# A flag that moves by a small DMA and VectorE in place of a 1x1 matmul, and another order at the start, in a graph attention kernel

## The chip, the cores and the metric

The kernel runs on 1 core of one Trainium2 chip. The metric is the device time in microseconds of one execution. The engines are named as the profile names them: PE is TensorE (matmul), PEld its weight load, DVE is VectorE, ACT is ScalarE, POOL is GpSimd, SP is SyncE, which issues the DMAs here.

## What is computed

One graph attention layer on 32 graphs of 512 nodes with 1024 features, a residual and a layer norm. Cut to what matters:

```python
Wh = matmul(h, W)                             # h: (32, 512, 1024), W: (1024, 1024)
e = leaky_relu(Wh1 + Wh2, 0.2)                # per node and head: Wh times a, both halves
att = softmax(where(adj == 0, NEG_INF, e))    # over the neighbours
att = att * adj
h_prime = matmul(att, Wh)                     # 16 heads of 64 features
x = layernorm(h + elu(h_prime))
```

Since e depends on the row alone, the softmax of a row is a scale per row and head, and h_prime is adj times Wh, then scaled.

## The kernel before

A batch is one graph. Its 512 nodes are T = 4 tiles of 128 rows. Matmuls run on float32r operands that are split into a high and a low part: W_high and W_low, xT_high and xT_low, Wh_high and Wh_low. Per tile t the products x W fill two PSUM banks, h = 0 and h = 1 of 512 columns (L229 to L231): K = 8 steps of three matmuls each. ACT copies a bank to Wh_high (L357), DVE subtracts to get Wh_low (L424), multiplies by a_sum (L428) and sums each head (L433). After the four tiles PE aggregates (L247, L249): for each output tile and half, four pairs of matmuls of adjT with Wh_high and Wh_low. adjT is split as well; its low part adjT_low is needed only if some row of adj is wide, with a sum of squares over 4096 squared. So the program carries a flag per batch. ACT squares each adj tile and sums the rows (L351), DVE counts in each partition the tiles whose row is over the bound, into wide_rows, one number per partition (L526), and PE sums the 128 numbers by a 1x1 matmul with a tile of ones, in the middle of the last product, at k = 2 of h = 1 (L281). ACT copies the sum to wide_count as an integer (L363). PE waits for wide_count at k = 7 (L284), and after the product its sequencer loads it into a register (L288) and branches (L289) between two forms of the aggregation, with adjT_low and without.

Every engine has its own program in a fixed order, and semaphores tie them. SP's queue holds the loads and stores in the order of the code: per tile xT of two tiles ahead, x, adjT and adj of the next batch, and one store of the batch before (L197 to L214). DVE's order in tile t = 3: the residual of the batch before (L408), the x split (L400), the neighbour count (L507), the adjT split (L512), the wide rows (L526), the first half's split (L424, L428), the exponents of the softmax (L450 to L457), the residual sum and mean of the batch before (L414, L418), the scales (L465 to L475), then the second half's split.

Batch 0 and batch 31 are written out; a loop runs over the other 30, two in a turn, so it has two copies of a batch. Ahead of batch 0 W is loaded in 8 pieces through the four z tiles and split by ACT (L333) and DVE (L493); the first product runs beside it, piece by piece. SP loads the second xT tile behind the W pieces (L187), and then the first adj tiles and the broadcast of a (L190). DVE sums the two halves of a (L499) behind the W splits and ahead of the second x split.

Of the kernel before, what the change touches and what calls it, by code (L numbers as in the profile page):

```python
# [5 lines left out]
P = 128  # L6
BANK = 512
# [14 lines left out]
def gat_layer(nc, x, xT, adj, adjT_rows, W, a, out):  # L22
    B, N, D = x.shape
    H = a.shape[1]
    F = D // H
# [14 lines left out]
    with ExitStack() as ctx:  # L40
# [27 lines left out]
        ones = sb("ones", [P, 1])  # L68
# [35 lines left out]
        wide_ps = psum("wide_ps", [P, BANK])  # L104
# [21 lines left out]
        wide_summed = sem("wide_summed")  # L126
# [37 lines left out]
        def _(sp):  # L164
# [17 lines left out]
            for k in range(T):  # L182
                sp.dma_start(z[:, k, :], W_rows[:, k, :]).then_inc(W_loaded[k], 16)
            for k in range(T, K):
                sp.wait_ge(W_low_ready, k - T + 1)
                sp.dma_start(z[:, k - T, :], W_rows[:, k, :]).then_inc(W_loaded[k - T], 16)
            load_xT(1, 1)  # L187
# [8 lines left out]
            def batch(b, first, last):  # L196
                for t in range(T):  # L197
                    n = T * b + t
                    if t < 2 or not last:
                        sp.wait_ge(xT_low_ready, n + 1)  # L200
                        load_xT(n + 2, t)
                    if not first:
                        sp.wait_ge(residual_ready, n - T + 1)
                    load_x(n, t)
                    if not last:
                        sp.wait_ge(adjT_low_ready, n + 1)
                        load_adjT(n + T, t)
                        sp.wait_ge(cnt_ready, n + 1)
                        sp.wait_ge(adj_sq_ready, n + 1)
                        load_adj(n + T, t)  # L210
                    if not first and t > 0:
                        store(n - T - 1, t - 1)
                if not first:
                    store(T * b - 1, T - 1)  # L214
# [8 lines left out]
        def _(pe):  # L223
# [40 lines left out]
            pe.wait_ge(const_ready, 6)  # L264

            def batch(b, first, last):

                for t in range(T):
# [5 lines left out]
                    for h in range(HALVES):  # L274
                        if not first or t >= 2:
                            pe.wait_ge(Wh_a_ready, 2 * n + h - 3)
                        for k in range(K):
                            if t == T - 1 and h == 1 and k == 2:

                                pe.wait_ge(wide_ready, b + 1)  # L280
                                nc.tensor.matmul(wide_ps[0:1, 0:1], wide_rows[:], ones[:],  # L281
                                                 start=True, stop=True).then_inc(wide_summed, 1)
# [14 lines left out]
        def _(act):  # L297
# [33 lines left out]
            for k in range(K):  # L331
                act.wait_ge(W_loaded[k % T], 16 * (k // T + 1))
                nc.scalar.activation(W_high[:, k, :], z[:, k % T, :], ACT.Copy).then_inc(W_high_ready, 1)  # L333
                if k == 0:
                    split_x(0, 0, 0, True)

            def batch(b, first, last):
                for t in range(T):
# [3 lines left out]
                    if t < T - 1 or not last:  # L342
                        split_x(b, n + 1, t + 1, first and t == 0)
# [11 lines left out]
                    for h in range(HALVES):  # L355
# [5 lines left out]
                        if h == 0 and t == T - 1:  # L361
                            act.wait_ge(wide_summed, b + 1)
                            nc.scalar.activation(wide_count[:], wide_ps[0:1, 0:1], ACT.Copy)\  # L363
                                .then_inc(wide_count_ready, 1)
# [32 lines left out]
        def _(dve):  # L397
# [23 lines left out]
            def split_Wh(n, t, h, start):  # L421
# [4 lines left out]
                if h == 0 and not start:  # L426
                    dve.wait_ge(head_sum_ready, n)
                nc.vector.tensor_tensor(Wh_a[:, cols], Wh_ps[2 * (t % 2) + h][:], a_sum[:, cols],  # L428
# [62 lines left out]
            for k in range(K):  # L491
# [3 lines left out]
                if k == 0:  # L495
                    split_x(0, 0)
            dve.wait_ge(a_loaded, 16)
            a_parts = elu_neg[:].rearrange("p q (h s f) -> p (q h) s f", s=2, f=F)
            nc.vector.tensor_tensor(a_sum[:].rearrange("p (h f) -> p h f", f=F), a_parts[:, :, 0, :],  # L499
                                    a_parts[:, :, 1, :], ALU.add).then_inc(a_sum_ready, 1)  # L500
            dve.wait_ge(a_sum_ready, 1)
# [13 lines left out]
            def batch(b, first, last):  # L515
                for t in range(T):
# [3 lines left out]
                    if t < T - 1 or not last:  # L520
# [12 lines left out]
                    if t == T - 1:  # L533
                        scales(b, 0, first)
# [32 lines left out]
        def _(pool):  # L567
            for const, value in ((half_power, -0.5), (nodes, float(N)), (inverse_D, 1.0 / D), (eps, EPS),
                                 (neg_inf, NEG_INF), (ones, 1.0)):
                pool.memset(const[:], value).then_inc(const_ready, 1)  # L570
            pool.wait_ge(const_ready, 6)
# [62 lines left out]
```

## Time and profile before

| | us |
|---|---|
| median of 3 runs (1904.41 to 1908.32) | 1906.15 |
| the profiled execution's own time | 1905.46 |
| its span in the profile | 1903.7 |
| PE busy (matmul) | 1875.3 |
| DVE busy | 1396.4 |
| ACT busy | 1005.1 |
| POOL busy | 296.6 |

The profile page gives one execution. Busy times are shares of the span, 99% for PE. The engine that sets the end is read from the chain of work that ended last, not from the busy times alone. Matmul rows are longer than the distance between matmuls, as they overlap; the distance of their starts is what counts. A row with a q behind the engine's name is of that engine's sequencer.

### The profile page before, as it was taken

What the parts mean: (1) busy time and instruction counts of PE and PEld (TensorE: products, weight loads), DVE (VectorE), ACT (ScalarE), POOL (GpSimd) and SP (SyncE); (2) the same over time, 40 slices, a digit from 0 to 9 for tenths busy, and PEclk for the clock granted to TensorE, in tenths of its full rate; (3) what the DMA queues carried; (4) which work ended last, traced back from release to release, by engine and by line L of the source; (5) the groups of instructions that cost most, each with busy time, mean ns of one, the idle gap of its engine ahead of it and who ended that gap; (6) DMA issues with size and microseconds to landing.
All of it is one profiled execution on the core that took longest, in us unless ns stands there. A gap on an engine that the chain in (4) does not pass through costs nothing.

```text
span 1903.7 us, 28079 instructions
## 1 busy us (share of the span) xinstructions
PE 1875.3 (99%) x8256; PEld 1540.7 (81%) x8256; DVE 1396.4 (73%) x2697; ACT 1005.1 (53%) x1513; POOL 296.6 (16%) x1034
## 2 busy tenths in 40 slices
PE   7999999999999999999999999999999999999996
PEld 6888888888888888888888888888888888888885
DVE  5677767777777777777777777777777767777776
ACT  4346554455544465544555445554446554455546
POOL 0011111111111111111111111111111111111112
PEclk9999999999999999999999999999999999999998
DMA  7344443344433444334444444443344443344422
GB/s 282 94 155 146 154 143 132 132 143 159 145 134 129 155 159 152 133 130 148 143 154 143 132 132 148 164 141 132 132 159 149 154 137 132 139 143 154 143 100 100
DMA packets 93477, 273.99 MB, mean 144 GB/s; under 512 B 10384, under 2 KB 10384, under 8 KB 93328
## 3 DMA queue, kind: packets, MB, share of 16 engines
q1 hardware_dynamic: 93456, 273.72, 42.6%
q8 instruction: 12, 0.20, 0.0%
q14 instruction: 9, 0.07, 0.0%
HBM read 206.57 MB, written 67.11 MB: 144 GB/s over the span
## 4 chain that ended last, share of the span: by engine, by line
PE 98%; DMA 1%; DVE 0%; ACT 0%; POOL 0%; SPq 0%; issue 0%; POOLq 0%; DVEq 0%
PE Wh_ps L229 25%; PE Wh_ps L231 24%; PE Wh_ps L230 24%; PE hp_ps L249 12%; PE hp_ps L247 12%; DMA elu_neg<-in_a 0%; PE wide_ps L281 0%; DVE W_low L493 0%; DMA z<-in_W 0%; POOL rstd L596 0%; POOL var_eps L594 0%; ACT z L316 0%; DVE xT_low L400 0%; DVE a_sum L499 0%; ACT a_sum L322 0%
## 5 line engine op out<-in xcount | busy, mean ns | idle before, releaser
L229 PE MATMUL Wh_ps<-W_high,xT_high 128*128 128x512 f32 x2048 | 802.8, 392 | 11.5 <-DVE xT_low L400 11.5
L230 PE MATMUL Wh_ps<-W_low,xT_high 128*128 128x512 f32 x2048 | 798.5, 390 | 0.0
L231 PE MATMUL Wh_ps<-W_high,xT_low 128*128 128x512 f32 x2048 | 798.4, 390 | 0.0
L229 PEld LDWEIGHTS Wh_ps<-W_high,xT_high 128*128 128x128 f32 x2048 | 385.4, 188 | 92.1 <-issue 8.8
L231 PEld LDWEIGHTS Wh_ps<-W_high,xT_low 128*128 128x128 f32 x2048 | 385.4, 188 | 80.9
L230 PEld LDWEIGHTS Wh_ps<-W_low,xT_high 128*128 128x128 f32 x2048 | 385.6, 188 | 79.1
L424 DVE TENSOR_TENSOR Wh_low<-Wh_ps,Wh_high 128x512 fp32r<-128x512 f32 x256 | 176.4, 689 | 305.7 <-ACT Wh_high L357 303.7
L249 PE MATMUL hp_ps<-Wh_low,adjT 128*128 128x512 f32 x1024 | 398.5, 389 | 0.1
L247 PE MATMUL hp_ps<-Wh_high,adjT 128*128 128x512 f32 x1024 | 398.3, 389 | 0.0
L357 ACT ACTIVATE Wh_high<-Wh_ps 128x512 fp32r<-128x512 f32 x256 | 150.9, 589 | 264.2 <-PE Wh_ps L231 264.2
L485 DVE TENSOR_TENSOR z<-hp_ps,att_scale 128x512 f32<-128x512 f32 x256 | 177.1, 692 | 151.8 <-PE hp_ps L249 147.6
L322 ACT ACTIVATE elu_neg<-z,minus_mean 128x1024 f32<-128x1024 f32 x126 | 144.8, 1149 | 261.8 <-DVE minus_mean L418 261.8
L580 POOL TENSOR_TENSOR cnt<-nodes,cnt 128x1 f32<-128x1 f32 x128 | 73.3, 572 | 1014.4 <-DVE nonzero L507 1014.4
L249 PEld LDWEIGHTS hp_ps<-Wh_low,adjT 128*128 128x128 f32 x1024 | 192.2, 188 | 40.4 <-issue 0.5
L247 PEld LDWEIGHTS hp_ps<-Wh_high,adjT 128*128 128x128 f32 x1024 | 192.2, 188 | 39.9
L316 ACT ACTIVATE z<-z,shift,rstd 128x1024 f32<-128x1024 f32 x128 | 158.2, 1236 | 47.4 <-POOL shift L599 47.4
L428 DVE TENSOR_TENSOR Wh_a<-Wh_ps,a_sum 128x512 f32<-128x512 f32 x256 | 174.2, 681 | 0.0
L433 DVE TENSOR_REDUCE head_sum<-Wh_a 128x16 f32<-128x1024 f32 x128 | 155.9, 1218 | 3.3
L400 DVE TENSOR_TENSOR xT_low<-xT_tile,xT_high 128x1024 fp32r<-128x1024 f32 x128 | 155.9, 1218 | 0.0
L414 DVE SCALAR_TENSOR_TENSOR z<-z,elu_neg 128x1024 f32<-128x1024 f32 x126 | 153.3, 1216 | 0.0
L408 DVE SCALAR_TENSOR_TENSOR elu_neg<-elu_neg,x_tile 128x1024 f32<-128x1024 f32 x126 | 153.2, 1216 | 0.0
L347 ACT ACTIVATE adjT<-adjT_tile 128x512 fp32r<-128x512 int32 x128 | 79.2, 618 | 125.8 <-PE hp_ps L249 125.8
(63 smaller groups left out, 1187.4 us busy)
## 6 DMA issues: line engine op xcount, KB each, us to landing
xT_tile<-in_xT SPq DMA_DIRECT2D x128, 512.0 KB, 4.8
x_tile<-in_x SPq DMA_DIRECT2D x128, 512.0 KB, 3.3
out<-z SPq DMA_DIRECT2D x128, 512.0 KB, 3.9
adjT_tile<-in_adjT SPq DMA_DIRECT2D x128, 256.0 KB, 2.6
adj_tile<-in_adj SPq DMA_DIRECT2D x128, 256.0 KB, 2.8
z<-in_W SPq DMA_DIRECT2D x8, 512.0 KB, 4.9
elu_neg<-in_a SPq DMA_DIRECT2D x1, 1024.0 KB, 8.8
```

The source lines that it names most:

```text
L229: nc.tensor.matmul(bank[:], high, W_high[:, k, cols], start=(k == 0), stop=False)
L230: nc.tensor.matmul(bank[:], high, W_low[:, k, cols], start=False, stop=False)
L231: return nc.tensor.matmul(bank[:], low, W_high[:, k, cols], start=False, stop=(k == K - 1))
L247: nc.tensor.matmul(hp_ps[h][:], weights, Wh_high[:, j, cols], start=(j == 0 and part is adjT), stop=False)
L249: done = nc.tensor.matmul(hp_ps[h][:], weights, Wh_low[:, j, cols], start=False, stop=(j == T - 1 and part is adj_parts[-1]))
L316: nc.scalar.activation(z[:, t, :], z[:, t, :], ACT.Identity, bias=shift[:, t:t + 1], scale=rstd[:, t:t + 1]).then_inc(norm_ready, 1)
L400: nc.vector.tensor_tensor(xT_low[:, t % 2, :, :], xT_tile[:, t % 2, :, :], xT_high[:, t % 2, :, :].bitcast(F32), ALU.subtract).then_inc(xT ...
L414: nc.vector.scalar_tensor_tensor(z[:, t, :], z[:, t, :], 0.0, place[t], ALU.max, ALU.add, accum_out=row_sum[:, t:t + 1]).then_inc(y_ready, 1)
L424: nc.vector.tensor_tensor(Wh_low[:, t, cols], Wh_ps[2 * (t % 2) + h][:], Wh_high[:, t, cols].bitcast(F32), ALU.subtract).then_inc(Wh_low_r ...
L428: nc.vector.tensor_tensor(Wh_a[:, cols], Wh_ps[2 * (t % 2) + h][:], a_sum[:, cols], ALU.mult).then_inc(Wh_a_ready, 1)
L433: nc.vector.tensor_reduce(head_sum[:, t, :], Wh_a[:].rearrange("p (h f) -> p h f", f=F), AX.X, ALU.add).then_inc(head_sum_ready, 1)
L485: nc.vector.tensor_tensor(z[:, t, h * BANK:(h + 1) * BANK].rearrange("p (a f) -> p a f", f=F), hp_ps[h][:].rearrange("p (a f) -> p a f", f=F),
```

## The change

Three things are done. The 1x1 matmul, its PSUM bank, the ones and the ACT copy go; in their place SP moves the 128 numbers of wide_rows by a DMA into one row of one partition, wide_line, and DVE takes the maximum of that row into wide_count, ahead of the scales. The second x tile is loaded ahead of the last four pieces of W and split on ACT and DVE behind the fifth piece. The sum of a is made on DVE in batch 0, behind the first split of Wh.

```diff
@@ SP @@
             for k in range(T):
                 sp.dma_start(z[:, k, :], W_rows[:, k, :]).then_inc(W_loaded[k], 16)
+            load_xT(1, 1)
             for k in range(T, K):
                 sp.wait_ge(W_low_ready, k - T + 1)
                 sp.dma_start(z[:, k - T, :], W_rows[:, k, :]).then_inc(W_loaded[k - T], 16)
-            load_xT(1, 1)
...
                         load_adj(n + T, t)
+                    if t == T - 1:
+                        sp.wait_ge(wide_ready, b + 1)
+                        sp.dma_start(wide_line[:], wide_rows[:]).then_inc(wide_moved, 16)
                     if not first and t > 0:
                         store(n - T - 1, t - 1)
@@ PE @@
-            pe.wait_ge(const_ready, 6)
...
                         for k in range(K):
-                            if t == T - 1 and h == 1 and k == 2:
-
-                                pe.wait_ge(wide_ready, b + 1)
-                                nc.tensor.matmul(wide_ps[0:1, 0:1], wide_rows[:], ones[:],
-                                                 start=True, stop=True).then_inc(wide_summed, 1)
                             if t == T - 1 and h == 1 and k == K - 1:
                                 pe.wait_ge(wide_count_ready, b + 1)
                             done = product(t, k, h)
@@ ACT @@
                 if k == 0:
                     split_x(0, 0, 0, True)
+                if k == T:
+                    split_x(0, 1, 1, True)
...
                         if h == 0 and t == T - 1:
-                            act.wait_ge(wide_summed, b + 1)
-                            nc.scalar.activation(wide_count[:], wide_ps[0:1, 0:1], ACT.Copy)\
-                                .then_inc(wide_count_ready, 1)
                             softmax_exp(b, 0)
@@ DVE @@
+                if start:
+                    sum_a()
+                    dve.wait_ge(a_sum_ready, 1)
                 nc.vector.tensor_tensor(Wh_a[:, cols], Wh_ps[2 * (t % 2) + h][:], a_sum[:, cols],
                                         ALU.mult).then_inc(Wh_a_ready, 1)
...
                 if k == 0:
                     split_x(0, 0)
-            dve.wait_ge(a_loaded, 16)
-            a_parts = elu_neg[:].rearrange("p q (h s f) -> p (q h) s f", s=2, f=F)
-            nc.vector.tensor_tensor(a_sum[:].rearrange("p (h f) -> p h f", f=F), a_parts[:, :, 0, :],
-                                    a_parts[:, :, 1, :], ALU.add).then_inc(a_sum_ready, 1)
-            dve.wait_ge(a_sum_ready, 1)
+                if k == T:
+                    split_x(1, 1)
...
                     if not first:
                         residual_sum(n - T, t)
                     if t == T - 1:
+                        dve.wait_ge(wide_moved, 16 * (b + 1))
+                        nc.vector.tensor_reduce(wide_count[:], wide_line[:], AX.X, ALU.max).then_inc(wide_count_ready, 1)
                         scales(b, 0, first)
```

The order of instructions on DVE at the start, before and then after (W_low is a weight piece's low part, xT_low an x tile's; the second xT_low is the second tile's):

```order
L493 TENSOR_TENSOR W_low<-z,W_high 128x1024 [waits W_high_ready]
L400 TENSOR_TENSOR xT_low<-xT_tile,xT_high 128x1024 [waits xT_high_ready]
L493 TENSOR_TENSOR W_low<-z,W_high 128x1024 [waits W_high_ready] x7
L499 TENSOR_TENSOR a_sum<-elu_neg 128x1024 [waits a_loaded]
L400 TENSOR_TENSOR xT_low<-xT_tile,xT_high 128x1024 [waits xT_high_ready,a_sum_ready]
```

```order
L490 TENSOR_TENSOR W_low<-z,W_high 128x1024 [waits W_high_ready]
L394 TENSOR_TENSOR xT_low<-xT_tile,xT_high 128x1024 [waits xT_high_ready]
L490 TENSOR_TENSOR W_low<-z,W_high 128x1024 [waits W_high_ready] x4
L394 TENSOR_TENSOR xT_low<-xT_tile,xT_high 128x1024 [waits xT_high_ready]
L490 TENSOR_TENSOR W_low<-z,W_high 128x1024 [waits W_high_ready] x3
L507 TENSOR_SCALAR nonzero,cnt<-adj_tile 128x512 [waits adj_loaded0]
L512 TENSOR_TENSOR adjT_low<-adjT_tile,adjT 128x512 [waits adjT_ready]
L418 TENSOR_TENSOR Wh_low<-Wh_ps,Wh_high 128x512 [waits Wh_high_ready]
L500 TENSOR_TENSOR a_sum<-elu_neg 128x1024 [waits a_loaded]
```

The second tile's xT_low moved ahead of the last three pieces, and a_sum behind the first Wh_low.

DVE in the last tile of a loop batch, before and then after (the residual sum of the batch before, its mean, then the scales, which begin with mass):

```order
L457 TENSOR_SCALAR expo<-expo 128x96 [waits softmax_step]
L414 SCALAR_TENSOR_TENSOR z,row_sum<-z,elu_neg 128x1024 [waits residual_ready]
L418 TENSOR_SCALAR minus_mean<-row_sum 128x1 [waits y_ready]
L464 REGISTER_ALU
L465 TENSOR_TENSOR mass<-prob,cnt 128x3x16 [waits prob_ready]
L467 TENSOR_TENSOR mass<-prob,cnt 128x3x16
```

```order
L454 TENSOR_SCALAR expo<-expo 128x96 [waits softmax_step]
L408 SCALAR_TENSOR_TENSOR z,row_sum<-z,elu_neg 128x1024 [waits residual_ready]
L412 TENSOR_SCALAR minus_mean<-row_sum 128x1 [waits y_ready]
L535 TENSOR_REDUCE wide_count<-wide_line 1x1 [waits wide_moved]
L461 REGISTER_ALU
L462 TENSOR_TENSOR mass<-prob,cnt 128x3x16 [waits prob_ready]
L464 TENSOR_TENSOR mass<-prob,cnt 128x3x16
```

The reduce that writes wide_count stands between the mean and the scales.

PE at the end of the last product, after the change (the rows are the same before, under other line numbers; before, the 1x1 matmul stood 15 matmuls ahead of the row that waits for wide_count_ready):

```order
L232 MATMUL Wh_ps<-W_low,xT_high 128x512
L233 MATMUL Wh_ps<-W_high,xT_low 128x512
L231 MATMUL Wh_ps<-W_high,xT_high 128x512 [waits wide_count_ready]
L232 MATMUL Wh_ps<-W_low,xT_high 128x512
L233 MATMUL Wh_ps<-W_high,xT_low 128x512
L283 TENSOR_LOAD wide_count
L283 ISA x2
L284 COMPARE_AND_BRANCH
L249 MATMUL hp_ps<-Wh_high,adjT 128x512 [waits Wh_low_ready,adjT_low_ready]
```

Nothing moved in these rows but the source of the flag that the third one waits for.

## Rows read from the trace of the kernel before

**Rows 1.** The page: the span, and the chain of work that ended last, by engine
```profile
span 1903.7 us, 28079 instructions
...
PE 98%; DMA 1%; DVE 0%; ACT 0%; POOL 0%; SPq 0%; issue 0%; POOLq 0%; DVEq 0%
```

**Rows 2.** Waits of PE over the whole span: total us, times, longest us
```profile
PE Wh_ps L229 <- DVE xT_low L400: 11.5, 2, 8.8
```

**Rows 3.** Timeline of PE, 22 to 29.5 us: start, us, engine, line, operation, [idle before]
```profile
22.46 0.39 PE L231 MATMUL Wh_ps<-W_high,xT_low 128*128 128x512 f32 x1
25.54 0.80 PE L229 MATMUL Wh_ps<-W_high,xT_high 128*128 128x512 f32 x1 [2.70 <-DVE xT_low L400]
...
28.64 0.39 PE L230 MATMUL Wh_ps<-W_low,xT_high 128*128 128x512 f32 x1
```

**Rows 4.** Timeline of DVE at the second x tile
```profile
23.00 1.23 DVE L499 TENSOR_TENSOR a_sum<-elu_neg 128x1024 f32<-128x1024 f32 x1 [2.84 <-DMA elu_neg<-in_a]
24.26 1.23 DVE L400 TENSOR_TENSOR xT_low<-xT_tile,xT_high 128x1024 fp32r<-128x1024 f32 x1
```

**Rows 5.** Table by stretches: us, busy by engine, granted clock, DMA share, GB/s
```profile
25.60:28.50 2.90, 2.90 (x7) 2.32 (x8) 2.90 (x7) 0.18 (x1) 1.08 (x4) 0.50 0.99 363
```

**Rows 6.** Timeline of ScalarE, last two weight pieces
```profile
15.79 1.06 ACT L333 ACTIVATE W_high<-z 128x1024 fp32r<-128x1024 f32 x1 [1.43 <-DMA z<-in_W]
17.85 1.06 ACT L333 ACTIVATE W_high<-z 128x1024 fp32r<-128x1024 f32 x1 [1.00 <-DMA z<-in_W]
```

**Rows 7.** Timeline of PE, one batch of the loop, last product and start of aggregation
```profile
231.08 0.39 PE L231 MATMUL Wh_ps<-W_high,xT_low 128*128 128x512 f32 x1
231.48 0.19 PE L281 MATMUL wide_ps<-ones,wide_rows 128*1 128x1 f32 x2
231.60 0.50 PE L229 MATMUL Wh_ps<-W_high,xT_high 128*128 128x512 f32 x1
231.94 0.39 PE L230 MATMUL Wh_ps<-W_low,xT_high 128*128 128x512 f32 x1
...
235.14 0.39 PE L229 MATMUL Wh_ps<-W_high,xT_high 128*128 128x512 f32 x1
...
235.82 0.39 PE L247 MATMUL hp_ps<-Wh_high,adjT 128*128 128x512 f32 x1
```

**Rows 8.** Timeline of ScalarE, same batch
```profile
231.71 0.16 ACT L363 ACTIVATE wide_count<-wide_ps 1x1 int32<-1x1 f32 x1 [0.68 <-PE wide_ps L281]
```

**Rows 9.** Timeline of DVE, same batch
```profile
235.01 0.15 DVE L418 TENSOR_SCALAR minus_mean<-row_sum 128x1 f32<-128x1 f32 x1
235.10 0.21 DVE L465 TENSOR_TENSOR mass<-prob,cnt 128x48 f32<-128x48 f32 x1
```

**Rows 10.** One line's instructions, L433: count, ns min/median/max, first and last start
```profile
L433 DVE TENSOR_REDUCE head_sum<-Wh_a x128: 1209/1220/1222, 29.1 to 1877.3; 128x16 f32<-128x1024 f32 x128
```

**Rows 11.** Timeline of SP's queue, same batch
```profile
232.03 0.33 SPq L172 DMA_DIRECT2D adj_tile<-in_adj  x1
232.55 0.36 SPq L179 DMA_DIRECT2D out<-z  x1
```

**Rows 12.** Landing of single DMAs: adj at 232.03, store at 232.55, all stores
```profile
DMA to landing us min/median/max: 2.9/2.9/2.9
...
DMA to landing us min/median/max: 3.7/3.7/3.7
...
DMA to landing us min/median/max: 2.6/3.9/5.4
```

**Rows 13.** PE's sequencer: flag load, branch in this batch and at 174.1, next step
```profile
L288 PEldq TENSOR_LOAD <-wide_count x32: 298/300/622, 56.1 to 1868.9; - x32
...
L289 PEldq COMPARE_BRANCH  x1: 212/212/212, 232.6 to 232.6; - x1
...
L289 PEldq COMPARE_BRANCH  x1: 2350/2350/2350, 174.1 to 174.1; - x1
...
L244 PEldq ALU_OP  x8: 32/32/32, 232.9 to 234.9; - x8
```

More of the change, by code:

```diff
@@ L67, in gat_layer @@
         wide_count = sb("wide_count", [1, 1], I32)
-        ones = sb("ones", [P, 1])
+        wide_line = sb("wide_line", [1, P])
         z = sb("z", [P, T, D])
@@ L103, in gat_layer @@
         hp_ps = [psum(f"hp_ps{h}", [P, BANK]) for h in range(2)]
-        wide_ps = psum("wide_ps", [P, BANK])
         W_loaded = [sem(f"W_loaded{i}") for i in range(T)]
@@ L125, in gat_layer @@
         wide_ready = sem("wide_ready")
-        wide_summed = sem("wide_summed")
+        wide_moved = sem("wide_moved")
         wide_count_ready = sem("wide_count_ready")
@@ L341, in batch @@
                         exp_z(n - T, t)
-                    if t < T - 1 or not last:
-                        split_x(b, n + 1, t + 1, first and t == 0)
+                    if (t < T - 1 or not last) and not (first and t == 0):
+                        split_x(b, n + 1, t + 1)
                     act.wait_ge(adjT_loaded[t], 16 * (b + 1))
@@ L496, in _, with sum_a @@
                     split_x(0, 0)
-            dve.wait_ge(a_loaded, 16)
-            a_parts = elu_neg[:].rearrange("p q (h s f) -> p (q h) s f", s=2, f=F)
-            nc.vector.tensor_tensor(a_sum[:].rearrange("p (h f) -> p h f", f=F), a_parts[:, :, 0, :],
-                                    a_parts[:, :, 1, :], ALU.add).then_inc(a_sum_ready, 1)
-            dve.wait_ge(a_sum_ready, 1)
+                if k == T:
+                    split_x(1, 1)
+            def sum_a():
+                dve.wait_ge(a_loaded, 16)
+                a_parts = elu_neg[:].rearrange("p q (h s f) -> p (q h) s f", s=2, f=F)
+                nc.vector.tensor_tensor(a_sum[:].rearrange("p (h f) -> p h f", f=F), a_parts[:, :, 0, :],
+                                        a_parts[:, :, 1, :], ALU.add).then_inc(a_sum_ready, 1)
             def count_neighbours(b, n, t, start):
@@ L519, in batch @@
                         add_x(n - T, b - 1, t)
-                    if t < T - 1 or not last:
+                    if (t < T - 1 or not last) and not (first and t == 0):
                         split_x(n + 1, t + 1)
@@ L568, in _ @@
             for const, value in ((half_power, -0.5), (nodes, float(N)), (inverse_D, 1.0 / D), (eps, EPS),
-                                 (neg_inf, NEG_INF), (ones, 1.0)):
+                                 (neg_inf, NEG_INF)):
                 pool.memset(const[:], value).then_inc(const_ready, 1)
-            pool.wait_ge(const_ready, 6)
+            pool.wait_ge(const_ready, 5)
             def row_bounds(n, t, start):
```

## The prediction

> **What bounds the kernel now.** I read the page first. The span is 1903.7 us, and the chain of work that ended last is 98% TensorE (PE) [rows 1], so a change is worth what it does to the gaps between PE's matmuls. The list of PE's waits has one line: 11.5 us in two waits, both for xT_low (L400), the longer 8.8 us [rows 2]. That one is the start of the kernel, before the first weights are there; the other, 2.7 us, stands before the second x tile. The list does not hold a third loss, which only PE's timeline shows: around the 1x1 matmul of each batch the matmuls stand apart by more than their usual 0.227 us. I then read one batch of the loop closely, the one whose 1x1 matmul is at 231.48 us (the other 29 of the loop have the same pattern), with DVE's, SP's and the PE sequencer's rows beside it.
>
> **Part 1: the x tile and a_sum in the first batch.** The last matmul of the first product starts at 22.46, so the next was due at 22.69; it came at 25.54 [rows 3], 2.85 us late. It waited for xT_low, which stood on DVE behind the sum of a (23.00 to 24.26) [rows 4], and that sum waited for its broadcast load. After the idle time the granted clock was 0.50, the lower level of 1.2 GHz, from 25.6 to 28.5 us [rows 5]: the 7 steps from 25.54 to 28.64 took 3.10 us in place of 7 x 0.227 = 1.59, another 1.51 us. The new order puts xT_low ahead of the last three weight splits on DVE and the sum of a behind the first Wh_low. Removed: 2.85 + 1.51 = 4.36 us.
>
> What it costs: the x tile's load (512 KB) goes onto SP's queue ahead of the last four weight loads of the same size. ScalarE takes the last two weight pieces as they land, at 15.79 and 17.85, 2.06 us apart [rows 6]. PE takes up the eighth piece at 21.3 (five steps before 22.46); its W_low is ready at about 20.2, one ScalarE and one DVE instruction (1.06 and 1.23 us) behind the landing. So about 1.1 us of a delay is covered; a whole piece's 2.06 us would cost 0.9, none costs nothing. I take 0.3: the moved instructions of ScalarE and DVE, of the same length, fall into the time in which both wait for weights. After that the sum of a, later on DVE, is wanted for the third tile's product only, 10 us later. Sum of part 1: -4.1 us, between -3.5 and -4.4.
>
> **Part 2: what leaves PE in each batch.** Without the 1x1 matmul the matmul that now starts at 231.94 would start two steps after 231.08, at 231.53 [rows 7]: -0.41 us in each of 30 loop batches. The ScalarE copy that goes with it (0.16 us) stands in idle time; removing it is worth nothing. The removed memset is at the start of GpSimd, beside the first loads: nothing.
>
> **Part 3: where the flag comes from now.** PE's wait for the flag still stands before the last group of three matmuls (k = 7 of the second half). Before, the flag was written at 231.71 + 0.16 = 231.87 [rows 8], 3.3 us ahead of that group at 235.14. Now it is the result of a reduce on DVE that stands in order behind the residual sum and the mean. That place is where L465 starts today, 235.10 [rows 9]; DVE works without a break from 231 on, so the reduce cannot come earlier. Its price: L433 takes 1.22 us for 1024 elements [rows 10] and L465 0.21 for 48; the straight line between them gives 0.28 us for 128. With the data there in time the flag is written at 235.38.
>
> Whether the data are there: the transfer takes the place on SP's queue of the store that now starts at 232.55, behind the adj load issued at 232.03 [rows 11]. The trace has no such small transfer. Its neighbours on the queue landed at 232.03 + 2.9 = 234.9 and 232.55 + 3.7 = 236.3 [rows 12]; it moves 512 bytes, the store 512 KB. Bounds: 234.9, which is before DVE's place and costs nothing, and 236.3. I take 235.3, nearer to the first: it has next to nothing to move of its own. Flag then at 235.6, bounds 235.4 and 236.6. DVE's wait delays what is queued behind it, the scales (L465 to L475) and the split of the second half; that split waits for PE's product anyway, and PE needs it only 14 matmuls (3.2 us) into the aggregation, so I add nothing.
>
> **Part 4: what PE loses.** Without the 1x1 matmul the group k = 7 is due at 235.14 - 0.41 = 234.73 and starts at 235.65: 0.9 us of waiting. That is not all. Behind those three matmuls PE's sequencer loads the flag into a register, checks it and branches. Today this runs from 231.9 to 232.8: 0.30 us of load, register work, then a compare and branch of 0.21 us from 232.6, and the first step of the new side at 232.9 [rows 13], 1.03 us behind the flag. It is free because 15 matmuls are queued ahead of it, 3.4 us of work. With the flag at 235.6 only three are left, 0.68 us. The same steps then end at 235.6 + 1.03 = 236.63; 0.05 from there to the engine and a first weight load that nothing hides (0.11: the step behind the 1x1 matmul, from 231.60 to 231.94, is 0.34 in place of 0.23) give 236.8 for a matmul that is at 235.82 today [rows 7]. So each loop batch loses 1.0 us net: with the bounds of the flag, 0.8 and 2.0. One branch took 2.35 us in place of 0.21, in the first turn of the loop [rows 13]; that one is hidden now and will not be: +2.1 once. The first and last batch have no residual sum or no x split ahead of the flag; their flag comes about in time, and I count 0 for them.
>
> The load of the flag took 0.30 us in the median of 32 batches and 0.62 at most [rows 13]. The Trainium skill (DMA: Bandwidth & Descriptors, section Latency and other measured facts) gives a floor of about 600 ns for `tensor_load`. By that, as an estimate, each batch would lose 0.3 us more and the time would be some 1943; the trace differs, and the measurement decides.
>
> **Sum.** 30 x 1.0 + 2.1 - 4.1 = +28.0 us. The profiled execution took 1905.46 us (0.7 under the median of the runs, 1906.15): 1905.5 + 28 = 1933.5. With the bounds of the flag: 30 x 0.8 = 24 gives 1927, 30 x 2.0 = 60 gives 1964.
>
> **Rivals.**
> 1. The transfer does not queue and lands before DVE's place. Mechanism: another transfer's bulk does not hold it up, so the flag is at 235.38 and the loss per batch 0.8: 1927. For: 512 bytes. Against: the loads of a batch land in the order of their issue, 234.9 and 236.3 [rows 12]. The Trainium skill (DMA: Bandwidth & Descriptors, section Anatomy of one DMA — SWDGE (gpsimd) path) gives about 2.0 us as the fixed cost of a DMA on that path; by that, as an estimate, it lands at about 234.6, and this rival holds.
> 2. The transfer takes long: 128 pieces of 4 bytes into one partition are a shape that no row shows. If it lands 1 to 2 us behind 235.3, each batch loses 2.0 to 3.0: 1963 to 1993. The longest store landed 5.4 us after its issue [rows 12]; from 232.55 that would be 237.9.
> 3. The clock falls. After 2.85 us of idle PE got 0.50 for seven matmuls, 1.5 us. Now PE would idle 0.9 and then 0.4 us in each batch. If that lowers the clock every time: 30 x 1.5 = +45, 1978; in one batch of three: 1948. Against: the 0.2 to 0.4 us of today leave it at 1.00.
> 4. Faster. The flag is in time: then only the gains count, 30 x 0.41 + 4.1 = 16.4, 1889. It decides at the point where the flag plus 1.2 us is no later than 235.82 - 0.41 = 235.41, so with a flag at 234.2. Against: DVE would have to reach the reduce 1.2 us sooner, and its rows are closed; the change puts the reduce behind the residual sum, not ahead.
> 5. No change: the branch overlaps with the three matmuls and the flag comes 0.6 us sooner than I think, so that a batch loses about 0.1: 1907.
>
> **How the numbers follow.** Forecast 50% (1928 to 1950), rival 1 18%, rival 2 13%, rival 3 9%, rival 4 6%, rival 5 4%. The likeliest gives 1934. The range takes in the forecast, rival 1 and the near halves of rivals 2 and 3, and at its lower end 0.3 us a batch of branch that is hidden after all: 1917 to 1966. A measurement of this kernel can tell about 0.2% (4 us) from no change. Faster 6%, same 4%, slower 90%.
>
> **What the profile after would show.** Part 1: no PE wait of 2.7 us at the second x tile, no clock of 0.50 near 26 us, the second product some 4 us sooner. Part 2: no wide step. Parts 3 and 4: a wait of PE for DVE's reduce of about 0.9 us in each loop batch, a second gap of about 0.4 us before the first aggregation matmul, PE's idle time up by some 40 us in all, and the sequencer's load of the flag only 0.7 us before the first aggregation matmul is due. It is wrong if the reduce starts well before the mean's place, if the three matmuls hide the branch, or if the transfer lands more than 1 us behind the adj load.

## The result, and the profile after

The changed kernel takes 1937.3 us (median of 4 runs, 1936.1 to 1938.3) beside 1906.2 for the kernel before on the same chip: a ratio of 1.0162, with an interval of 1.0145 to 1.018. It is slower by 31 us.

The page of the changed kernel: the span, busy time by engine, and the chain of work that ended last.

```profile
span 1935.6 us, 28011 instructions
...
PE 1880.9 (97%) x8192; PEld 1536.3 (79%) x8192; DVE 1405.1 (73%) x2729; ACT 999.9 (52%) x1481; POOL 295.2 (15%) x1033
...
PE 81%; DVE 10%; issue 5%; DMA 2%; ACT 1%; SPq 0%; POOL 0%; DVEq 0%; POOLq 0%
```

The chain was 98% PE [rows 1]. Now DVE, "issue" and DMA have entered it: PE waits, and for several things. The waits of PE name two of them (total us, times, longest us):

```profile
PE Wh_ps L231 <- DVE wide_count L535: 19.4, 31, 1.1
PE Wh_ps L231 <- DVE xT_low L394: 8.8, 1, 8.8
PE hp_ps L249 <- issue: 8.5, 20, 3.3
```

Of the two waits for xT_low [rows 2] one is left, the wait for the first weights. New are a wait for DVE's flag in nearly every batch, and idle time ahead of the first aggregation matmul (L249) that no semaphore explains.

**The start.** PE's timeline at the eighth piece of W and at the second x tile, and the time window of [rows 5] (us, busy by engine, granted clock, DMA share, GB/s):

```profile
20.73 0.39 PE L233 MATMUL Wh_ps<-W_high,xT_low 128*128 128x512 f32 x1
21.02 0.50 PE L231 MATMUL Wh_ps<-W_high,xT_high 128*128 128x512 f32 x1
...
22.27 0.39 PE L233 MATMUL Wh_ps<-W_high,xT_low 128*128 128x512 f32 x1
22.50 0.40 PE L231 MATMUL Wh_ps<-W_high,xT_high 128*128 128x512 f32 x1
```

```profile
25.60:28.50 2.90, 2.90 (x15) 2.40 (x14) 2.01 (x3) 0.75 (x1) 0.00 (x0) 1.00 1.03 400
```

The second product starts at 22.50, an ordinary step of 0.23 us behind the last matmul of the first, where it was 3.08 [rows 3]; the clock stays at 1.00. The longer step to 21.02 lies inside the first product: there PE takes up the eighth piece of W, whose W_low DVE finished at 20.96 only.

**One loop batch**, the one that answers to [rows 7] (its aggregation starts 5.62 us later than before, at 241.44). PE, DVE and SP's queue:

```profile
239.22 0.39 PE L233 MATMUL Wh_ps<-W_high,xT_low 128*128 128x512 f32 x1
240.26 0.50 PE L231 MATMUL Wh_ps<-W_high,xT_high 128*128 128x512 f32 x1 [0.65 <-DVE wide_count L535]
240.59 0.39 PE L232 MATMUL Wh_ps<-W_low,xT_high 128*128 128x512 f32 x1
240.83 0.40 PE L233 MATMUL Wh_ps<-W_high,xT_low 128*128 128x512 f32 x1
241.44 0.51 PE L249 MATMUL hp_ps<-Wh_high,adjT 128*128 128x512 f32 x1 [0.22 <-issue]
```

```profile
239.75 0.15 DVE L412 TENSOR_SCALAR minus_mean<-row_sum 128x1 f32<-128x1 f32 x1
239.93 0.27 DVE L535 TENSOR_REDUCE wide_count<-wide_line 1x1 int32<-1x128 f32 x1
```

```profile
236.77 0.33 SPq L171 DMA_DIRECT2D adj_tile<-in_adj  x1
237.21 0.49 SPq L212 DMA_DIRECT2D wide_line<-wide_rows  x1
237.89 0.44 SPq L178 DMA_DIRECT2D out<-z  x1
```

The three matmuls of k = 7 were due at 239.45; the flag is written at 240.20 and they start at 240.26. The landing of the small transfer (L212), over all 32 batches, and the sequencer's load of the flag and the branch in this batch:

```profile
DMA to landing us min/median/max: 2.4/2.7/3.7
```

```profile
L283 PEldq TENSOR_LOAD <-wide_count x1: 322/322/322, 240.3 to 240.3; - x1
...
L284 PEldq COMPARE_BRANCH  x1: 212/212/212, 240.9 to 240.9; - x1
```

The transfer lands at 237.21 + 2.7 = 239.91, just as DVE gets to the reduce. The load of the flag, which began 4 us ahead of the aggregation before [rows 13], begins at 240.3, after the wait: its end and the branch's are what the matmul at 241.44 comes behind.

**Two stretches that differ.** A stretch is the time from the first aggregation matmul of one batch to that of the next; the loop has two batches in a turn. PE's timeline in the loop's first batch and at the branch in its second, the granted clock behind that branch, and the branch over all batches:

```profile
118.72 0.50 PE L249 MATMUL hp_ps<-Wh_high,adjT 128*128 128x512 f32 x1 [0.98 <-issue]
...
175.71 0.40 PE L233 MATMUL Wh_ps<-W_high,xT_low 128*128 128x512 f32 x1
179.39 0.79 PE L249 MATMUL hp_ps<-Wh_high,adjT 128*128 128x512 f32 x1 [3.28 <-issue]
```

```profile
178.20:184.80 6.60, 5.41 (x13) 4.27 (x14) 0.69 (x1) 1.24 (x1) 0.93 (x3) 0.50 0.42 161
```

```profile
L284 PEldq COMPARE_BRANCH  x32: 208/208/3337, 55.7 to 1904.2; - x32
```

One branch took 3.34 us, and PE ran at half its clock, the lower level of 1.2 GHz, for some 5.5 us behind the gap.

**Where the 31.9 us of span are** (1935.6 less 1903.7), by the start of each batch's first aggregation matmul, which is 60.06 in the first batch before and 56.27 after, 1872.81 and 1904.66 in the last:

| part of the span | before, us | after, us | difference |
|---|---|---|---|
| up to the first batch's aggregation | 60.06 | 56.27 | -3.8 |
| 28 ordinary stretches, each | 58.47 | 59.42 | 28 x 0.955 = +26.7 |
| the two stretches from 115.66 to 241.44 (118.52 to 235.82 before) | 117.30 | 125.78 | +8.5 |
| the last stretch | 58.39 | 58.77 | +0.4 |
| the rest | 30.85 | 30.92 | +0.1 |

### The profile page after: what moved, and what is told of

The parts are those of the page before. It is cut to its first block, busy times and chain, and to the rows that moved or that the text cites. A ratio compares the mean times of both kernels' runs of the same rounds, so it can differ in the third digit from the quotient of the medians.

```text
span 1935.6 us, 28011 instructions
## 1 busy us (share of the span) xinstructions
PE 1880.9 (97%) x8192; PEld 1536.3 (79%) x8192; DVE 1405.1 (73%) x2729; ACT 999.9 (52%) x1481; POOL 295.2 (15%) x1033
## 4 chain that ended last, share of the span: by engine, by line
PE 81%; DVE 10%; issue 5%; DMA 2%; ACT 1%; SPq 0%; POOL 0%; DVEq 0%; POOLq 0%
PE Wh_ps L231 19%; PE Wh_ps L233 19%; PE Wh_ps L232 19%; PE hp_ps L249 12%; PE hp_ps L251 12%; DVE Wh_low L418 2%; DVE Wh_a L425 2%; DMA wide_line<-wide_rows 1%; DVE z L408 1%; DVE nonzero L507 1%; DVE xT_low L394 1%; ACT Wh_high L354 1%; DVE elu_neg L402 1%; DVE adjT_low L512 1%; DVE wide_count L535 0%
## 5 line engine op out<-in xcount | busy, mean ns | idle before, releaser
L249 PE MATMUL hp_ps<-Wh_high,adjT 128*128 128x512 f32 x1024 | 403.6, 394 | 10.3 <-issue 8.5
L249 PEld LDWEIGHTS hp_ps<-Wh_high,adjT 128*128 128x128 f32 x1024 | 193.1, 189 | 63.9 <-issue 24.5
L344 ACT ACTIVATE adjT<-adjT_tile 128x512 fp32r<-128x512 int32 x128 | 79.2, 619 | 125.8 <-PE hp_ps L251 125.8
```

Of the source, the lines that this page charges most:

```text
L249: nc.tensor.matmul(hp_ps[h][:], weights, Wh_high[:, j, cols], start=(j == 0 and part is adjT), stop=False)
```

## The experiments

The theory, A in the expectations: in each loop batch PE pays for a path of two parts. The flag is late because two things end together, the landing of the transfer and DVE's place behind the residual sum; and since PE waits for it, the register load and the branch behind it run with PE's queue empty. Rivals: DVE's place alone is late (B); what is paid is the wait at the head of the three matmuls, and matmuls that run during it win it back (E). Below, sums over the loop are of PE's steps beyond their usual 0.2275 us, over its 30 batches: in the changed kernel 24.0 us at the wait and 13.75 ahead of the aggregation (3.45 of it at 179.39).

### The two parts of the change, each alone

The start alone is the kernel before with the second x tile's and the sum's new places; the flag alone is the changed kernel with those undone:

```diff
@@ the flag alone, SP (ACT and DVE in the same way) @@
-            load_xT(1, 1)
             for k in range(T, K):
                 sp.wait_ge(W_low_ready, k - T + 1)
                 sp.dma_start(z[:, k - T, :], W_rows[:, k, :]).then_inc(W_loaded[k - T], 16)
+            load_xT(1, 1)
```

> The kernel before with the first part of the change alone (second x tile ahead of the last four weight pieces, the sum of a in batch 0); the flag still goes by the 1x1 matmul. Theory (the start is worth the wait of 2.85 us and the stretch at the lower clock of 1.5 us, and nothing later gives it back): 1906.2 - 4.2 = 1902. Rival (PE runs ahead only to wait for the next x tile or weight piece, so the gain is lost again): 1905 to 1906, with a new wait of PE near 34 us.

> The changed kernel with the order of the start undone: the flag's new path alone. Theory (the parts add): 1937.3 + 4.2 = 1941.5, with PE waits for the reduce of about 0.9 us in the loop batches as in the changed kernel. Rival (the earlier start is what sets the flag's transfer against the other loads, and the flag alone costs less): 1930 or below.

The start alone: 1900.8 us, 0.9972 of before (0.9962 to 0.9983), a gain of 5.8 us. The flag alone: 1943.5, 1.0193 (1.0176 to 1.021), a loss of 36.9. The sum, +31.1, is the change's. The waits of PE, of the start alone and of the flag alone:

```profile
PE Wh_ps L229 <- DVE xT_low L402: 8.8, 1, 8.8
```

```profile
PE Wh_ps L231 <- DVE wide_count L527: 20.5, 31, 1.9
PE Wh_ps L231 <- DVE xT_low L392: 11.9, 2, 8.8
PE hp_ps L249 <- issue: 8.1, 15, 3.6
```

The two parts add up. By stretches they do so within 1.2 us: up to the first aggregation -5.4 and +2.7 against -3.8, in the two stretches that differ -0.3 and +9.9 against +8.5, in the 28 ordinary ones 0 and +25.8 against +26.7.

### Which of the two makes the flag late

Three edits of the changed kernel: the reduce ahead of the residual sum on DVE; the transfer ahead of the adjacency loads on SP; both.

```diff
@@ DVE @@
                         exponents(b, 0, first)
+                        dve.wait_ge(wide_moved, 16 * (b + 1))
+                        nc.vector.tensor_reduce(wide_count[:], wide_line[:], AX.X, ALU.max).then_inc(wide_count_ready, 1)
...
                     if t == T - 1:
-                        dve.wait_ge(wide_moved, 16 * (b + 1))
-                        nc.vector.tensor_reduce(wide_count[:], wide_line[:], AX.X, ALU.max).then_inc(wide_count_ready, 1)
                         scales(b, 0, first)
@@ SP @@
                     load_x(n, t)
+                    if t == T - 1:
+                        sp.wait_ge(wide_ready, b + 1)
+                        sp.dma_start(wide_line[:], wide_rows[:]).then_inc(wide_moved, 16)
...
                         load_adj(n + T, t)
-                    if t == T - 1:
-                        sp.wait_ge(wide_ready, b + 1)
-                        sp.dma_start(wide_line[:], wide_rows[:]).then_inc(wide_moved, 16)
```

> The changed kernel with the reduce moved ahead of the residual sum on DVE (right behind the exponents). In the changed kernel the transfer lands within 0.2 us of the place where DVE can start the reduce, so theory A (place and transfer bound it together) says that the place alone gains nothing: DVE then waits for the transfer some 1.3 us, the flag comes at the same time, 1937 (1935 to 1940). Theory B (DVE's place alone sets the flag) says the flag comes 1.3 us sooner and PE's wait before the last three matmuls (0.8 to 0.9 us a batch) is gone: 1937 - 27 = 1910.

> The changed kernel with the small transfer issued ahead of the adjT and adj loads of the last tile, in place of behind them: it lands about 0.7 to 1 us sooner. Theory A (place and transfer bound it together): the reduce starts as soon as DVE gets there, 0.1 us a batch sooner: 1934 (1932 to 1936). Theory C (the transfer alone sets the flag): 0.7 to 0.9 us a batch, 1937 - 24 = 1913.

> The changed kernel with both moves: the small transfer issued ahead of the adjT and adj loads, and the reduce ahead of the residual sum. Each alone gained nothing (1936.8 and 1939.7). Theory A (place and transfer bound the flag together, and all of the loss is the flag's lateness): the flag comes 1.2 to 1.3 us sooner, no wait before the last three matmuls, and of the branch 0 to 0.4 us a batch stays in sight (the register load took 0.3 to 0.8 us where transfers were under way): 1890 to 1903, most likely 1897, faster than the kernel before. Rival D (a wait on this flag ahead of the last group costs PE about a microsecond whenever it is met, as the queue behind it is short): 1915 or more.

The reduce first: 1936.8 us, 1.0158 (1.0141 to 1.0175), no different. DVE's timeline of a loop batch shows why:

```profile
239.28 0.21 DVE L454 TENSOR_SCALAR expo<-expo 128x96 f32<-128x96 f32 x1
240.78 0.27 DVE L532 TENSOR_REDUCE wide_count<-wide_line 1x1 int32<-1x128 f32 x1 [1.29 <-DMA wide_line<-wide_rows]
```

DVE now stands idle for 1.29 us until the transfer is there. The transfer early: 1939.7, 1.0175 (1.0158 to 1.0192), where 1934 was expected. Its landing, the waits of PE and the load of the flag:

```profile
DMA to landing us min/median/max: 1.9/1.9/2.2
```

```profile
PE hp_ps L249 <- issue: 17.4, 30, 3.9
PE Wh_ps L231 <- DVE wide_count L535: 15.9, 30, 0.5
```

```profile
L283 PEldq TENSOR_LOAD <-wide_count x32: 299/618/801, 52.5 to 1906.0; - x32
```

The transfer lands 0.8 us sooner after its issue, and the wait at k = 7 falls from 24.0 to 20.7 us in sum, 0.11 a batch, as expected: now DVE's place is late. But the load of the flag takes 0.62 us in the median in place of 0.31, and the gap ahead of the aggregation grows from 13.75 to 21.6. That was not in the expectation; it has an experiment of its own below.

Both: 1897.5 us, 0.9951 (0.9934 to 0.9968), as expected, and faster than the kernel before. DVE and PE in a loop batch:

```profile
233.82 0.21 DVE L454 TENSOR_SCALAR expo<-expo 128x96 f32<-128x96 f32 x1
233.94 0.27 DVE L532 TENSOR_REDUCE wide_count<-wide_line 1x1 int32<-1x128 f32 x1
```

```profile
234.91 0.39 PE L231 MATMUL Wh_ps<-W_high,xT_high 128*128 128x512 f32 x1
...
235.36 0.39 PE L233 MATMUL Wh_ps<-W_high,xT_low 128*128 128x512 f32 x1
235.58 0.40 PE L249 MATMUL hp_ps<-Wh_high,adjT 128*128 128x512 f32 x1
```

With the flag at 234.21, 1.37 us ahead of the aggregation, both gaps are gone, in 28 of the 30 loop batches; of the others one is that of the long branch (3.5 us), and in the other the load of the flag took 1.08 us (0.6 us). So B alone falls, and a queue alone too: the flag is late by whichever of the two ends last.

### What is paid behind the flag

Three edits of the changed kernel: the wait two matmuls later; no branch; no transfer, the reduce taking one number that is already in its partition.

```diff
@@ the wait at the third matmul, PE's product() @@
                 nc.tensor.matmul(bank[:], high, W_low[:, k, cols], start=False, stop=False)
+                if t == T - 1 and h == 1 and k == K - 1:
+                    pe.wait_ge(wide_count_ready, flag)
                 return nc.tensor.matmul(bank[:], low, W_high[:, k, cols], start=False, stop=(k == K - 1))
...
-                            if t == T - 1 and h == 1 and k == K - 1:
-                                pe.wait_ge(wide_count_ready, b + 1)
```

```diff
@@ no branch, PE @@
-                wide = pe.value_load(wide_count[0:1, 0:1], min_val=0, max_val=N)
-                with pe.If(wide > 0):
-                    aggregate(b, first, (adjT, adjT_low))
-                with pe.Else():
-                    aggregate(b, first, (adjT,))
+                aggregate(b, first, (adjT,))
```

```diff
@@ no transfer, DVE (and SP's three lines go) @@
-                        dve.wait_ge(wide_moved, 16 * (b + 1))
-                        nc.vector.tensor_reduce(wide_count[:], wide_line[:], AX.X, ALU.max).then_inc(wide_count_ready, 1)
+                        dve.wait_ge(wide_ready, b + 1)
+                        nc.vector.tensor_reduce(wide_count[:], wide_rows[0:1, 0:1], AX.X, ALU.max).then_inc(wide_count_ready, 1)
```

> The changed kernel with PE's wait for the flag ahead of the third matmul of the last group in place of the first. Theory A (the first aggregation matmul comes at a fixed time behind the flag, by register load and branch; the matmuls of the last group lie in that time): the wait in PE's rows shrinks by 0.45 us, the gap before the aggregation grows by as much, 1937 (1935 to 1939). Rival E (wait and branch are two losses that add): 1937 - 30 x 0.45 = 1924.

> The changed kernel without the register load and the branch: PE always aggregates without adjT_low (left out: the form with adjT_low, which these inputs do not use). The wait for the flag before the last three matmuls stays. Theory A: what is left is that wait, 0.8 + 0.1 us a batch, against 0.41 saved by the 1x1 matmul, and the start: 1906.2 + 30 x 0.5 - 5 = 1916; the one long branch in the loop's first turn and the stretch at the lower clock behind it (some 6 us) go too. Rival F (the gap before the aggregation has another cause than the branch, such as the split of Wh): 1935 to 1937.

> The changed kernel without the small transfer: DVE reduces one number of partition 0 at the same place (left out: the other 127 partitions' numbers). This measures the transfer by itself. Theory A (DVE's place is as late as the transfer): the flag comes about 0.1 us sooner, 1937 - 3 = 1934, and no more than 3 us either way, as the register load may take longer with the store issued sooner. Theory C (the transfer is what makes it late): 1915 or less.

The wait at the third matmul: 1931.1 us, 1.0133 (1.0114 to 1.0151), between the two expectations. PE in a loop batch:

```profile
293.57 0.39 PE L232 MATMUL Wh_ps<-W_low,xT_high 128*128 128x512 f32 x1
294.28 0.50 PE L235 MATMUL Wh_ps<-W_high,xT_low 128*128 128x512 f32 x1 [0.32 <-DVE wide_count L535]
295.39 0.50 PE L251 MATMUL hp_ps<-Wh_high,adjT 128*128 128x512 f32 x1 [0.60 <-issue]
```

What the wait gives up, the gap takes: 1.11 us from the released matmul to the aggregation here, 1.18 in the changed kernel (240.26 to 241.44). From 235.87 to 1839.15 lie 27 ordinary stretches of 59.38 us, beside 59.42; by E they would be two matmuls shorter, 58.97. Of the 6.7 us that its span is shorter, 4.2 are in the two stretches that differ (121.6 us for 125.8), which have no long branch here, 1.5 lie ahead of the first aggregation, and 1.0 in all the others together:

```profile
L284 PEldq COMPARE_BRANCH  x32: 208/208/430, 54.2 to 1897.4; - x32
```

One of its four runs took 1937.1, as A has it; the other three 1930.6 to 1931.6. So E falls, and A holds for the ordinary stretch.

No branch: 1915.5 us, 1.0041 (1.0027 to 1.0055), with 1916 expected. The gap at "issue" is gone from the list, the wait is not:

```profile
PE Wh_ps L231 <- DVE wide_count L531: 20.2, 30, 1.8
```

So 21.8 us of the time (1937.3 less 1915.5) hang on load and branch. Of the 19.6 us of span, 12.6 are in the 28 ordinary stretches (58.97 us for 59.42), 5.1 in the two that differ, and 1.8 ahead of the first aggregation and in the last stretch. The two still differ: the wait of 1.8 us is in one of them, and the clock is at 0.50 behind it, from 174.5 to 177.9. No transfer: 1929.6, 1.0112 (1.0096 to 1.0129), under the 1934 expected. I had counted the landing alone; the reduce itself became shorter as well:

```profile
L532 DVE TENSOR_REDUCE wide_count<-wide_rows x32: 130/130/134, 53.2 to 1896.3; 1x1 int32<-1x1 f32 x32
```

0.13 us in place of 0.27, and the wait at k = 7 fell by 0.24 a batch: 0.14 of shorter reduce and 0.1 of transfer. With the transfer gone the flag would still be late.

### The price of the 1x1 matmul

The start alone, with the 1x1 matmul three matmuls later (k = 3), where its operand is there in any case:

```diff
-                            if t == T - 1 and h == 1 and k == 2:
+                            if t == T - 1 and h == 1 and k == 3:
```

> The first part of the change (e1) with the 1x1 matmul kept, but one group later (k = 3 in place of 2). Of the 0.41 us that the 1x1 matmul costs a batch, some 0.18 are a wait for the row count on DVE; 0.68 us later that wait is gone, and the flag is still early: 1901 - 30 x 0.18 = 1895 to 1896. Rival (the 0.41 us are the price of the small matmul itself, whatever its place): 1901.

It takes 1901.0 us, 0.9969 (0.9958 to 0.9981), the same as at k = 2: the better value was missed. PE in a loop batch:

```profile
230.81 0.39 PE L231 MATMUL Wh_ps<-W_high,xT_low 128*128 128x512 f32 x1
231.13 0.19 PE L281 MATMUL wide_ps<-ones,wide_rows 128*1 128x1 f32 x2
231.25 0.50 PE L229 MATMUL Wh_ps<-W_high,xT_high 128*128 128x512 f32 x1
231.58 0.39 PE L230 MATMUL Wh_ps<-W_low,xT_high 128*128 128x512 f32 x1
```

The three steps from 230.81 to 231.58 take 0.77 us where two ordinary ones take 0.455: 0.32 us is the matmul's own price, and only 0.09 of the 0.41 was waiting. What was won, 30 x 0.09 = 2.7, a gap at the long branch took (4.98 us long here, and 2.5 us of waiting for "issue" ahead of the aggregation), whose cover became 0.68 us shorter; another 1.1 us of "issue" lies early in that stretch, and 0.8 us lies ahead of the first aggregation, most of it because the first matmuls of the kernel stand 0.43 us apart for three steps more.

### Why the load of the flag got slower

The transfer early as above, and SP holds the store until the flag is written:

```diff
                     if not first and t > 0:
+                        if t == T - 1:
+                            sp.wait_ge(wide_count_ready, b + 1)
                         store(n - T - 1, t - 1)
```

> e4 (the transfer ahead of the adjT and adj loads) with the store of the last tile's place held on SP until the flag is written. In e4 PE's register load took 0.3 to 0.8 us, 0.6 in the median, and it fell into the time of that store. If the store is what slows the register load, it takes 0.30 again, and the gap before the aggregation is as in the changed kernel: 1939.7 - 8 = 1932. If the other loads under way do it, the register load stays at 0.6 us: 1939 to 1941.

1934.1 us, 1.0145 (1.0129 to 1.016), with 1932 expected, and the load of the flag, and the gap:

```profile
L285 PEldq TENSOR_LOAD <-wide_count x32: 299/302/492, 52.3 to 1901.1; - x32
```

```profile
PE hp_ps L251 <- issue: 8.8, 15, 4.5
```

The median is 0.30 again in place of 0.62: the store, 512 KB out of SBUF, slowed it. An ordinary stretch is 59.29 us for 59.56 with the transfer early; but the long branch took 4.5 us here, and the two stretches that differ are 129.3 us for 126.4. Why the changed kernel, in which a store is on its way as well, has 0.31 is not settled. Its load starts 2.24 to 2.86 us behind the store's issue, and takes 0.30 to 0.46; with the transfer early it starts 2.14 us behind it.

### A version that beats both

Both moves, the row count on DVE ahead of the neighbour count, and the reduce another step earlier, ahead of the exponents:

```diff
-                    count_neighbours(b, n, t, first and t == 0)
-                    split_adj(n, t)
                     if t == T - 1:
                         dve.wait_ge(adj_sq_ready, n + 1)
...
+                    count_neighbours(b, n, t, first and t == 0)
+                    split_adj(n, t)
                     split_Wh(n, t, 0, first and t == 0)
                     if t == T - 1:
+                        dve.wait_ge(wide_moved, 16 * (b + 1))
+                        nc.vector.tensor_reduce(wide_count[:], wide_line[:], AX.X, ALU.max).then_inc(wide_count_ready, 1)
                         exponents(b, 0, first)
...
                     if t == T - 1:
-                        dve.wait_ge(wide_moved, 16 * (b + 1))
-                        nc.vector.tensor_reduce(wide_count[:], wide_line[:], AX.X, ALU.max).then_inc(wide_count_ready, 1)
                         scales(b, 0, first)
```

> As e5 (transfer ahead of the adjT and adj loads), but the row count that feeds the transfer stands ahead of the neighbour count on DVE, and the reduce ahead of the exponents: the flag comes about 1.2 us sooner than in e5 again. Theory A (only lateness costs): nothing is left to gain in 29 of 30 loop batches, where e5 has no gap any more; the one long branch in the loop's first turn (3.8 us of gap in e5, and a stretch at the lower clock behind it) is covered by 1.2 us more: 1897 - 1.2 to 4 = 1893 to 1896. Rival G (DVE now waits for the transfer, and that delays the softmax steps and the splits PE needs): 1900 or more.

1892.4 us, 0.993 (0.9917 to 0.9944): faster than the kernel before by 14 us. Its waits of PE:

```profile
PE Wh_ps L231 <- DVE xT_low L394: 8.8, 1, 8.8
PE hp_ps L249 <- issue: 2.1, 1, 2.1
```

The long branch (3.57 us in this kernel) still comes out by 2.1 us, since its cover is now 2.5 us and not all of it.

## Why the prediction held, and where it did not

Predicted were 1934 us, between 1917 and 1966; measured 1937.3. The 31.9 us of the profiled execution against the prediction's sum of 28.0:

| step | predicted | measured |
|---|---|---|
| part 1, the start | -4.1 | -4.5 |
| parts 2 to 4, 30 loop batches | 30 x 1.0 = +30.0 | 30 x 0.955 = +28.7 |
| part 4, the one long branch | +2.1 | 8.5 - 2 x 0.955 = +6.6 |
| first and last batch | 0 | +0.75 and +0.4 |

The sum came within 4 us because the errors of its terms lean both ways: the start and the 30 batches came out 1.7 us lower, the long branch and the first and last batch 5.6 us higher.

**Part 1** held in its mechanism: the wait of 2.85 us and the low clock behind it (1.51 us) are gone, and 0.17 us is paid at the eighth piece of W (the two steps from 20.73 to 21.35 take 0.62 in place of 0.455), where the prediction had put 0.3. That makes -4.2. Another 0.34 us was luck, from a part of the start that the prediction did not count. The first matmuls of the kernel stand 0.43 us apart, up to 14.9 us before; this ends one to two steps sooner in the changed kernel, and five sooner in the start alone, which is 1.1 of its 5.7 us of span. With that the start alone gained more than the upper bound of 4.4 that the forecast had. The number of these steps varies by itself: the eleven kernels that share the new order have 7 to 13 of them, the two with the old order 13 and 14. Whether the order has a share in it, the runs do not tell.

**Part 2** held: -0.41 a batch. That 0.32 of it is the matmul's own price, and not a wait for its operand, only the experiment with the matmul at k = 3 told.

**Part 3** held. On the scale of [rows 9], which lies 4.74 us earlier, the reduce was placed at 235.10 and started at 235.19, took 0.27 us for 0.28 estimated, and the flag was written at 235.46 for 235.6. The transfer landed 0.3 us behind the adj load, for 0.4 taken. It does queue: 2.7 us behind the adjacency loads, 1.9 ahead of them. So rival 1 falls, though all that the landing costs beyond DVE's place is 0.1 us a batch. Rival 2 falls with it: the longest landing was 3.7 us. The Trainium skill (DMA: Bandwidth & Descriptors, section Anatomy of one DMA — SWDGE (gpsimd) path) gives about 2.0 us as a DMA's fixed cost on the path that GpSimd issues. The transfer here is issued by SP; its 1.9 us ahead of the adjacency loads are near that figure, the 2.7 of the changed kernel are not.

**Part 4** held in its mechanism: a wait of 0.80 us a batch (24.0 / 30; 0.9 predicted), and from the flag to the aggregation 1.24 us (240.20 to 241.44; 1.2 predicted). Taking the branch away took the second gap away and left the wait; letting two matmuls run during the wait moved the loss and did not lessen it in an ordinary stretch. That is what rival 5 needed and did not get. The net 0.955 us of an ordinary stretch is -0.41 for the 1x1 matmul, 0.80 of wait, 0.35 of gap ahead of the aggregation, and 0.1 for each of the two steps behind them, which take 0.33 us in place of 0.23. Rival 4's point, a flag at 234.2, is borne out from the other side: with both moves the flag is written at 234.21, which is 234.04 on the scale of before (its aggregation is due at 235.58 for 235.41), and nothing is lost. The Trainium skill (DMA: Bandwidth & Descriptors, section Latency and other measured facts) puts the floor of `tensor_load` at about 600 ns. The loads here took 0.30 us at least and 0.30 to 0.31 in the median, with single ones up to 1.08, and 0.62 in the median only in the kernel whose store was in the way.

The term that was mis-sized is **the one long branch**: "that one is hidden now and will not be: +2.1 once" was 6.6. The branch was longer, 3.34 us for 2.35, so that the gap ahead of the aggregation was 3.1 us longer than in the other stretches; behind the gap the clock fell to 0.50, which made the stretch behind it 2.6 us longer (62.05 for 59.42); and earlier, in the stretch that ends with the gap, the aggregation stood still once, at 118.72, for 1.1 us where the kernel before lost 0.35. Rival 3 had the clock fall in each batch; it fell once, behind the one gap that was long. **The first and last batch** were not free: in the first the transfer landed late (DVE idled 1.52 us for it), and PE lost 1.1 us there ahead of the aggregation, less 0.35 for the 1x1 matmul.

What makes the long branch long was not tried by an experiment, but the traces point to it. It took 2.35 us before, 3.34 after, 3.94 with both moves, 4.98 with the 1x1 matmul at k = 3, and with the wait at the third matmul no branch took over 0.43. It comes where the loop's second copy of the batch runs for the first time. The page of the changed kernel lists a DMA queue that carries instructions (packets, MB, share of 16 engines):

```profile
q8 instruction: 12, 0.20, 0.0%
```

In each of the eleven kernels with a long branch, one 16 KB packet of this queue lands during it, and the branch ends 1.3 to 1.5 us behind that landing: in the changed kernel the packet ran from 176.83 to 177.78, the branch from 175.80 to 179.14. With the wait at the third matmul the packet ran from 170.07 to 171.02, 4.6 us ahead of the branch, which then took 0.43. The halt of the aggregation before 118.72 lies 1.3 us behind such a packet too (116.15 to 117.40). So PE most likely waited for its program in both places. What stays open is what sets the packet's time: it began 0.1 us ahead of the branch before, 1.0 us into it after, and 2.7 us into it with the matmul at k = 3.

## What to carry to other kernels

A flag that steers a branch has a price behind it: if the engine waits for the flag, the register load, the branch and the first weight load behind them run on an empty queue, so the flag has to be there by the whole of that time (1.2 us here) before the last queued work ends, not by the moment of the wait. Moving a wait to later work wins nothing then; moving the flag's sources does, and where two run side by side (a transfer in a queue and a place on an engine) both have to move: one alone changed the time by 0 and +2 us, both by -40. Before a small operation is taken off the bounding engine (0.41 us a batch here), count what its result does behind it in the kernel as it is, and in which work's shadow.

## What the runs showed of the hardware

- A DMA of 128 pieces of 4 bytes from 128 partitions into one landed 1.9 us after its issue where one 512 KB load, issued 2.4 us earlier, was ahead of it on its queue, and 2.7 us behind the two adjacency loads.
- The sequencer's load of one number from SBUF took 0.30 us, and 0.62 in the median (0.80 at most) in the kernel in which a 512 KB store was issued about 2 us ahead of it; with the store held back it was 0.30 again.
- A compare and branch took 0.21 us, but 2.4 to 5.0 us once in a kernel (in all but one of those that branch), at the first run of the loop's second copy of the batch; it ended 1.3 to 1.5 us behind the landing of a 16 KB packet of the queue "instruction". A gap of 3.3 us on PE behind it was followed by some 5.5 us at the lower clock; in the last version a gap of 2.1 us was followed by none.
- A float32 matmul of 128x1 by 128x1 between matmuls of 128x512 costs 0.32 us, more than one of these (0.23).
